# A graph layer's source gathers: chunks of 128 by 8 edges before, chunks of 127 by 8 with indices turned on chip after

## The edit

Chunks become 127 partitions by 8 edges: 98 full ones and a last one of 432 edges, 54 by 8. Each full gather fetches 127 rows; the eight gathers of the last chunk fetch 54, 56, 57, 60, 61, 62, 63 and 64 rows, and only the first 54 of each are used. The indices of all chunks come in as long rows, one chunk to a partition, are cast to float32, turned by TensorE (four transposes to a PSUM tile) and copied back into tiles that hold the indices of all chunks; the per-chunk loads of indices go. There are eight slots instead of six, the attributes of a chunk come in two loads (112 and 15 partitions), the gathers are written out without a loop, and the targets relative to the window's base are made once for all chunks.

```diff
@@ -33,36 +10,39 @@
 AX_X = mybir.AxisListType.X
 
 P = 128
+Q = 127
 K = 8
 HALF = 4
 W = 96
-SLOTS = 6
+SLOTS = 8
 LN_EPS = 1e-5
 
 
 def build_gnn(nc, x, src, dst, edge_attr, w_edge, b_edge, eps, w1, b1, w2, b2, out):
     N, F = x.shape
     E = src.shape[0]
-    CHUNK = P * K
+    CHUNK = Q * K
     FULL = E // CHUNK
     REST = E - FULL * CHUNK
-    KL = 6
-    PL = REST // KL
+    PL = REST // K
     CHUNKS = FULL + 1
     ROUNDS = FULL // SLOTS
-    assert PL * KL == REST and PL <= P and PL % 16 == 0 and CHUNKS <= P
+    BODY = Q - Q % 16
+    HEIGHTS = (54, 56, 57, 60, 61, 62, 63, 64)
+    assert PL * K == REST and 0 < PL <= min(HEIGHTS) and max(HEIGHTS) <= Q and CHUNKS <= P
+    IDX_GROUP = 4
     NB = -(-N // W)
     XT = N // P
     XREST = N - P * XT
     XGROUPS = XT // HALF
     PAIRS = (NB - 1) // 2
-    assert CHUNKS % 2 == 0
     assert XGROUPS * HALF == XT and SLOTS % 2 == 0 and 3 <= SLOTS and ROUNDS * SLOTS <= FULL
+    assert K % IDX_GROUP == 0 and IDX_GROUP * CHUNKS <= 512
     TAIL = N - W
 
     def shape_of(t):
 
-        return (PL, KL) if isinstance(t, int) and t == CHUNKS - 1 else (P, K)
+        return (PL, K) if isinstance(t, int) and t == CHUNKS - 1 else (Q, K)
 
     def within(t, low, high):
 
...
@@ -103,13 +83,16 @@
             return ctx.enter_context(nc.semaphore(name))
 
 
-        src_idx = [sb(f"src_idx{s}", [P, K], I32) for s in range(SLOTS)]
-        dst_idx = [sb(f"dst_idx{s}", [P, K], I32) for s in range(SLOTS)]
+        src_rows = sb("src_rows", [CHUNKS, CHUNK], I32)
+        src_rows_f = sb("src_rows_f", [CHUNKS, CHUNK])
+        dst_rows_f = sb("dst_rows_f", [CHUNKS, CHUNK])
+        src_all = sb("src_all", [P, CHUNKS * K], I32)
+        dst_all = sb("dst_all", [P, CHUNKS * K])
+        rel_all = sb("rel_all", [P, CHUNKS * K])
         attr = [sb(f"attr{s}", [P, K, F]) for s in range(SLOTS)]
         x_src = [sb(f"x_src{s}", [P, K, F]) for s in range(SLOTS)]
         attr_t = [sb(f"attr_t{h}", [F + 1, HALF * P]) for h in range(2)]
         msg = [sb(f"msg{m}", [P, K, F]) for m in range(2)]
-        dst_f = sb("dst_f", [P, K])
         dst_rel = sb("dst_rel", [P, K])
         onehot = sb("onehot", [P, K, W])
...
@@ -212,45 +200,45 @@
 
         CHECKS = 4
         CONSTS = 8
-        LAST_START = E - CHUNK
+        FILL = CHUNK - REST
         BASES = slice(P, P + CHUNKS)
 
         block = ctx.enter_context(nc.Block())
 
         @block.sync
         def _(sp):
-            def load(start, s, pc, kc):
-
-                n = pc * kc
-                sp.dma_start(src_idx[s][0:pc, 0:kc],
-                             src[bass.ds(start, n)].rearrange("(p k) -> p k", k=kc)).then_inc(src_loaded[s], 16)
-                sp.dma_start(dst_idx[s][0:pc, 0:kc],
-                             dst[bass.ds(start, n)].rearrange("(p k) -> p k", k=kc)).then_inc(dst_loaded[s], 16)
-                sp.dma_start(attr[s][0:pc, 0:kc, :],
-                             edge_attr[bass.ds(start, n), :].rearrange("(p k) f -> p k f", k=kc)
+            sp.dma_start(src_rows[0:FULL, :], src[0:FULL * CHUNK].rearrange("(t e) -> t e", e=CHUNK)
+                         ).then_inc(src_loaded, 16)
+            sp.dma_start(src_rows[FULL:CHUNKS, 0:REST], src[FULL * CHUNK:E].rearrange("(t e) -> t e", e=REST)
+                         ).then_inc(src_loaded, 16)
+            sp.dma_start(src_rows[FULL:CHUNKS, REST:CHUNK], src[E - FILL:E].rearrange("(t e) -> t e", e=FILL)
+                         ).then_inc(src_loaded, 16)
+
+            def load(start, s, pc):
+
+                body = min(pc, BODY)
+                sp.dma_start(attr[s][0:body, :, :],
+                             edge_attr[bass.ds(start, body * K), :].rearrange("(p k) f -> p k f", k=K)
                              ).then_inc(attr_loaded[s], 16)
+                if pc > body:
+                    sp.dma_start(attr[s][body:pc, :, :],
+                                 edge_attr[bass.ds(start + body * K, (pc - body) * K), :
+                                           ].rearrange("(p k) f -> p k f", k=K)
+                                 ).then_inc(attr_loaded[s], 16)
 
             for s in range(SLOTS):
-                load(s * CHUNK, s, P, K)
+                load(s * CHUNK, s, Q)
             with sp.Fori(1, ROUNDS) as i:
                 for s in range(SLOTS):
                     start = sp.snap(i * (SLOTS * CHUNK) + s * CHUNK)
 
-                    sp.wait_ge(gathered[s], i * (16 * K))
-                    sp.sem_inc(sp_steps, 1)
-
                     sp.wait_ge(turned, i * (2 * SLOTS) + (2 * (s - SLOTS) + 2))
                     sp.sem_inc(sp_steps, 1)
-
-                    sp.wait_ge(dst_taken, i * SLOTS + (s - SLOTS + 1))
-                    sp.sem_inc(sp_steps, 1)
-                    load(start, s, P, K)
+                    load(start, s, Q)
             for t in range(ROUNDS * SLOTS, CHUNKS):
                 s, u = t % SLOTS, t - SLOTS
-                sp.wait_ge(gathered[s], 16 * K * (t // SLOTS))
                 sp.wait_ge(turned, 2 * u + 2)
-                sp.wait_ge(dst_taken, u + 1)
-                load(t * CHUNK, s, *shape_of(t))
+                load(t * CHUNK, s, shape_of(t)[0])
 
@@ -258,37 +246,27 @@
             nc.gpsimd.iota(row_i[:], pattern=[[0, 1]], base=0, channel_multiplier=1).then_inc(iotas_made, 1)
             nc.gpsimd.iota(window_base_i[:], pattern=[[W, NB]], base=0, channel_multiplier=0).then_inc(iotas_made, 1)
 
-            def gather(s, pc, kc):
-
-                for k in range(kc):
+            pool.wait_ge(src_ready, K // IDX_GROUP)
+            for t in range(CHUNKS):
+                s = t % SLOTS
+                if t >= SLOTS:
+
+                    pool.wait_ge(added, 2 * (t - SLOTS) + 2)
+                for k in range(K):
+                    pc = HEIGHTS[k] if t == CHUNKS - 1 else Q
                     nc.gpsimd.indirect_dma_start(
                         out=x_src[s][0:pc, k, :], out_offset=None, in_=x,
-                        in_offset=bass.IndirectOffsetOnAxis(ap=src_idx[s][0:pc, k:k + 1], axis=0),
+                        in_offset=bass.IndirectOffsetOnAxis(ap=src_all[0:pc, t * K + k:t * K + k + 1], axis=0),
                     ).then_inc(gathered[s], 16)
-
-            for s in range(SLOTS):
-                pool.wait_ge(src_loaded[s], 16)
-                gather(s, P, K)
-            with pool.Fori(1, ROUNDS) as i:
-                for s in range(SLOTS):
-
-                    pool.wait_ge(added, i * (2 * SLOTS) + (2 * (s - SLOTS) + 2))
-
-                    pool.wait_ge(src_loaded[s], i * 16 + 16)
-                    pool.sem_inc(pool_steps, 1)
-                    gather(s, P, K)
-            for t in range(ROUNDS * SLOTS, CHUNKS):
-                s = t % SLOTS
-                pool.wait_ge(added, 2 * (t - SLOTS) + 2)
-                pool.wait_ge(src_loaded[s], 16 * (t // SLOTS + 1))
-                gather(s, *shape_of(t))
 
         @block.scalar
         def _(act):
 
             act.dma_start(dst_rows[0:FULL, :], dst[0:FULL * CHUNK].rearrange("(t e) -> t e", e=CHUNK)
                           ).then_inc(rows_loaded, 16)
-            act.dma_start(dst_rows[FULL:CHUNKS, :], dst[LAST_START:E].rearrange("(t e) -> t e", e=CHUNK)
+            act.dma_start(dst_rows[FULL:CHUNKS, 0:REST], dst[FULL * CHUNK:E].rearrange("(t e) -> t e", e=REST)
+                          ).then_inc(rows_loaded, 16)
+            act.dma_start(dst_rows[FULL:CHUNKS, REST:CHUNK], dst[E - FILL:E].rearrange("(t e) -> t e", e=FILL)
                           ).then_inc(rows_loaded, 16)
             for j, w in enumerate((w_edge, w1, w2)):
                 act.dma_start(w_in[j][:], w).then_inc(weights_loaded, 16)
@@ -300,6 +278,15 @@
             act.dma_start(x_rows[:], x[0:P * XT, :].rearrange("(p j) f -> p j f", j=XT)).then_inc(x_loaded, 16)
             act.dma_start(x_rest[0:XREST, :], x[P * XT:N, :]).then_inc(x_loaded, 16)
 
+
+            act.wait_ge(rows_loaded, 48)
+            nc.scalar.activation(dst_rows_f[:], dst_rows[:], ACT.Copy).then_inc(dst_floated, 1)
+            for g in range(K // IDX_GROUP):
+                act.wait_ge(dst_turned, g + 1)
+                nc.scalar.activation(
+                    dst_all[0:Q, :].rearrange("p (t k) -> p k t", k=K)[:, g * IDX_GROUP:(g + 1) * IDX_GROUP, :],
+                    tp[g][0:Q, 0:IDX_GROUP * CHUNKS].rearrange("p (k t) -> p k t", t=CHUNKS),
+                    ACT.Copy).then_inc(dst_ready, 1)
 
             act.wait_ge(eps_ready, 1)
             by_tile = sums_t[:, 0:P * XT].rearrange("f (p j) -> f j p", j=XT)
@@ -421,7 +408,16 @@
             nc.vector.tensor_copy(window_base[:], window_base_i[:]).then_inc(consts, 1)
 
 
-            dve.wait_ge(rows_loaded, 32)
+            dve.wait_ge(src_loaded, 48)
+            nc.vector.tensor_copy(src_rows_f[:], src_rows[:]).then_inc(src_floated, 1)
+            for g in range(K // IDX_GROUP):
+                dve.wait_ge(src_turned, g + 1)
+                nc.vector.tensor_copy(
```

(76 more changed lines are left out.)

## The program it belongs to

```python
ea = edge_attr @ W_edge.T + b_edge
msg = relu(x[src] + ea)
aggr = segment_sum(msg, dst, num_segments=6250)
h = (1.0 + eps) * x + aggr
h = relu(h @ W1.T + b1)
return layernorm(x + h @ W2.T + b2, eps=1e-5)
```

## Baseline

| what | value |
|---|---|
| median of 3 runs | 1001.45 us |
| the profiled execution's span | 998.1 us |
| PE (matmuls) busy | 743.6 us, 75% |
| DVE busy | 342.3 us, 34% |
| ACT busy | 249.5 us, 25% |
| POOL busy | 738.6 us, 74% |
| gathers, L264 on POOL | 782, 737.9 us, 944 ns each; idle before them 243.3 us, 237.7 us of it "issue" |
| chain that ended last | POOL x_src L264 66%, issue 23%, DMA 3%, PE 3% |
| DMA moved | 88.04 MB, mean 88 GB/s |
| granted TensorE clock by slice, in tenths | 9989975766757667566667576675766565776756 |

### One profiled run, no edit

The page is one execution under the profiler, slowest core; times in us unless marked ns, Lnnn a source line. Parts: engine busy times, 40 slices in busy tenths (PEclk is TensorE's granted clock), DMA queues, the critical chain, the costliest instruction groups (busy, mean ns, idle before and its releaser), DMA issues.

```text
span 998.1 us, 17779 instructions
## 1 busy us (share of the span) xinstructions
PE 743.6 (75%) x4358; PEld 687.2 (69%) x4359; DVE 342.3 (34%) x1007; ACT 249.5 (25%) x604; POOL 738.6 (74%) x789
## 2 busy tenths in 40 slices
PE   0378779687787786978787968778778778768794
PEld 0267668676687776867776867768777768667684
DVE  0136533333333333333333333333333333333333
ACT  0344313121222121322121312122212122212131
POOL 5777777777777777777777777777777777777772
PEclk9989975766757667566667576675766565776756
DMA  7235443333333333334333333333334333333321
GB/s 221 60 76 120 115 97 84 90 87 87 83 90 84 90 83 91 81 93 85 89 85 89 86 88 84 90 82 92 83 91 84 90 84 91 82 92 82 71 47 30
DMA packets 90199, 88.04 MB, mean 88 GB/s; under 512 B 64914, under 2 KB 64914, under 8 KB 90052
## 3 DMA queue, kind: packets, MB, share of 16 engines
q0 software_dynamic: 25024, 38.45, 19.1%
q1 hardware_dynamic: 42288, 39.22, 14.6%
q10 hardware_dynamic: 22868, 10.15, 4.1%
HBM read 84.13 MB, written 3.61 MB: 88 GB/s over the span
## 4 chain that ended last, share of the span: by engine, by line
POOL 66%; issue 23%; DMA 3%; PE 3%; ACTq 1%; ACT 1%; POOLq 1%; DVE 1%; DVEq 0%; SPq 0%
POOL x_src L264 66%; DMA x_rest<-in_x 2%; PE ep L628 1%; ACT sums_t L313 1%; PE win L636 1%; ACTq L291 0%; ACTq L294 0%; POOLq L278 0%; PE tp L601 0%; PE tp L620 0%; DMA x_src<-in_x,src_idx 0%; ACT attr_t L321 0%; ACTq L295 0%; POOLq L275 0%; DMA src_idx<-in_src 0%
## 5 line engine op out<-in xcount | busy, mean ns | idle before, releaser
L264 POOL DMA_INDIRECT x_src<-in_x,src_idx x782 | 737.9, 944 | 243.3 <-issue 237.7
L628 PE MATMUL ep<-w_edge_t,attr_t 97*128 97x96 f32 x1564 | 324.0, 392 | 24.1 <-ACT attr_t L321 23.9
L628 PEld LDWEIGHTS ep<-w_edge_t,attr_t 97*128 97x128 f32 x1564 | 302.3, 297 | 53.9 <-ACT attr_t L321 53.6
L463 DVE TENSOR_TENSOR msg<-ep,x_src 128x384 f32<-128x384 f32 x196 | 100.8, 551 | 513.0 <-DMA x_src<-in_x,src_idx 426.8
L636 PE MATMUL win<-onehot,msg 128*96 128x96 f32 x1564 | 235.8, 334 | 2.4 <-DVE onehot L476 2.4
L636 PEld LDWEIGHTS win<-onehot,msg 128*96 128x96 f32 x1564 | 228.3, 248 | 2.6 <-ACT msg L330 2.6
L343 ACT ACTIVATE std<-mean_var,ln_eps 96x1 f32<-96x1 f32 x98 | 28.9, 295 | 671.1 <-DVE mean_var L508 657.6
L644 PE MATMUL hid<-sums_t,w_t 96*96 x196 | 48.0, 335 | 177.2 <-DVE sums_t L483 177.2
L644 PEld LDWEIGHTS hid<-sums_t,w_t 96*96 96x96 f32 x196 | 29.5, 198 | 196.7 <-issue 196.7
L620 PE MATMUL tp<-ident,attr 128*96 128x128 f32 (+1 forms) x782 | 139.8, 339 | 2.4 <-issue 2.4
L620 PEld LDWEIGHTS tp<-ident,attr 128*96 128x96 f32 (+1 forms) x782 | 113.9, 159 | 5.0 <-issue 2.5
(11 more groups left out here) (49 smaller groups left out, 83.4 us busy)
## 6 DMA issues: line engine op xcount, KB each, us to landing
attr<-in_edge_attr SPq DMA_DIRECT2D x97, 384.0 KB, 3.3
x_src<-in_x,src_idx POOLq DMA_INDIRECT x782
x_win<-in_x ACTq DMA_DIRECT2D x98, 36.0 KB
out<-y ACTq DMA_DIRECT2D x98, 36.0 KB
x_rows<-in_x ACTq DMA_DIRECT2D x1, 2304.0 KB
src_idx<-in_src SPq DMA_DIRECT2D x97, 4.0 KB
dst_idx<-in_dst SPq DMA_DIRECT2D x97, 4.0 KB, 1.8
dst_rows<-in_dst ACTq DMA_DIRECT2D x1, 388.0 KB
```

The source lines that it names most:

```text
L264: nc.gpsimd.indirect_dma_start(out=x_src[s][0:pc, k, :], out_offset=None, in_=x, in_offset=bass.IndirectOffsetOnAxis(ap=src_idx[s][0:pc, k ...
L463: nc.vector.tensor_tensor(msg[s % 2][0:pc, k0:k1, :], ep[h][0:pc, 0:(k1 - k0) * F].rearrange("p (k f) -> p k f", f=F), x_src[s][0:pc, k0:k ...
L628: last = nc.tensor.matmul(ep[h][0:pc, j * F:j * F + F], attr_t[h][:, j * P:j * P + pc], w_edge_t[:], start=True, stop=True)
```

## Forecast, written ahead of the run

The prediction took GpSimd's gathers as the bound: 792 at 1.10 us (0.14 us saved on each), 12.6 us of start, 15.5 us of tail and 3 us outside the span made 903 us, range 745 to 1012.

## On the chip

Run time went up by 168.8%.

The changed kernel takes 2693.1 us (median of 4, 2692.1 to 2694.0) against 1001.5 us before: ratio 2.688, 95% interval 2.685 to 2.692. It is 1692 us slower; the prediction was 903 us, range 745 to 1012.

The account below looks back on a forecast made before the run.

Parts of the forecast that it names:

- GpSimd bounds the kernel: GpSimd's gathers: 782 issued without a real wait from 6.62 us, each 0.944 us plus a 0.30 us gap, TensorE behind.
- if the rows then go to fewer shares, the work per share shrinks: Each gather's fixed 0.80 us: 127 is prime, so fewer than 16 shares might cut it; estimate 0.14 us a gather.
- bounds of "nothing" and TensorE's pace: Limits of the gain from fewer shares: none, or TensorE's 99 chunks at 5.75 us after 57 us, about 640 us.
- The estimate of 0.14 us less for each gather: GpSimd's gathers: a modest part of the fixed 0.80 us saved, giving 792 gathers at 1.10 us.
- The sum as written: Whole kernel: 792 times 1.10 us, 12.6 us start, 15.5 us tail and 3 us outside the span, given as 903 us.
- A row is worth about 1.1 ns: Gather time per row, from 112-row gathers at 0.925 us against 0.944: -1 us for 127 rows, -0.5 us for short ones.
- no row prices it: Effect of fewer shares on a gather's fixed 0.80 us: no profile row was said to give its size.
- The strongest case for a slower kernel: Gather cost independent of shares, start and ten more gathers outweighing the pauses: 1007 us; slower in all was given 0.38.
- GpSimd loses the longer pauses, 1.04 us instead of 0.30: GpSimd between gathers: unrolling removes 16 longer pauses, one every 60 us, for -12 us.
- The later start: First gather waits for long rows, a cast, eight transposes and two copies: 6 us, with 12.6 us of start in the sum.
- the ten gathers more: GpSimd issues 792 gathers instead of 782, a sure cost of about +12.5 us.
- Even on one engine that is hidden by eight slots: DMA landing: some 4 us of engine work per gather, even on one engine, stays hidden behind eight slots.

## Afterwards

### Why the prediction was wrong

The cause of the 1692 us is the gathers' height. Divide the height of an indirect DMA into as many equal shares as it allows, up to 16: GpSimd's time for the DMA goes by the rows in one share. 128 rows are 16 shares of 8 and take 0.944 us; 127 is prime, so it is one share, and takes 2.55 us. The changed kernel's last chunk, whose gathers have other heights, gives the steps between: 1.11 us for 57 rows (3 shares of 19), 1.27 us for 62 (2 of 31), 1.67 us for 61 (1 of 61), but 0.93 us for 64 (16 of 4). From 19 rows in a share on, one more row in it costs 13.3 ns. With the height alone put back to 128 in the changed kernel it took 1019.7 us; with the height alone made 127 in the kernel before it took 2684.6 us. Of the loss, 1269 us are longer gathers and 417 us are pauses between them, which were gone (2277.3 us) when the memory set aside for GpSimd's DMA descriptors was doubled from 16384 to 32768 bytes of each partition.

Point by point:

- "GpSimd bounds the kernel" was right, before and after: its gathers are 66% of the chain before and 75% after.
- The step that failed: "if the rows then go to fewer shares, the work per share shrinks", with bounds of "nothing" and TensorE's pace. The forecast saw that 127 has no equal shares, and took fewer shares for less work. It is the reverse: the time follows the rows per share. A gather of 122 rows (2 shares of 61) and one of 61 rows (1 share) both took 1.67 us. The estimate of 0.14 us less for each gather was 1.6 us more. (The sum as written, 792 times 1.10 us and 31.1 us, comes to 902 us, and with 1.244 less 0.14 us for a gather to 905 us; the 903 us lie between.)
- "A row is worth about 1.1 ns" and "no row prices it" used one reading of the one price that was there and left out the other. The 112-row gathers took about 0.925 us and the 128-row ones 0.944. Divided by 16 rows in all that is 1.1 ns; but both are 16 shares, of 7 and of 8 rows, so it can as well be 19 ns for one more row per share. By that reading 127 rows in one share cost 0.944 + 119 x 0.019 = 3.2 us. Measured were 2.55 us, the slope being 13.3 ns where it is straight. The two readings agree for every gather of the kernel before and differ by 2.3 us for the new one. The 19 ns are no firm price, as gathers with 4 to 8 rows in a share scatter between 0.92 and 0.96 us, but a rival of "slower, above 2500 us" could have been written from these rows.
- The strongest case for a slower kernel, that shares do not matter, was put at 1007 us. The changed kernel with its height put back to 128 rows comes close to that case, and took 1019.7 us. 12 us of that difference are a term that does not exist: "GpSimd loses the longer pauses, 1.04 us instead of 0.30". It came from the chain of the kernel before, whose pieces around one such pause are:

```profile
171.60 0.06 POOL x_src L264
171.66 0.05 issue
171.70 0.04 POOLq L277
171.74 0.04 issue
171.79 0.02 POOLq L278
171.81 1.04 issue
172.85 0.94 POOL x_src L264
```

  The same stretch in the timeline:

```profile
171.60 0.94 POOL L264 DMA_INDIRECT x_src<-in_x,src_idx  x1 [0.30 <-issue]
...
172.85 0.94 POOL L264 DMA_INDIRECT x_src<-in_x,src_idx  x1 [0.30 <-issue]
```

  The gather is at work until 172.54 us and the gap is the usual 0.30 us. The chain went over to the sequencer's instructions at the loop's turn and called the rest of the gather "issue"; the loop cost nothing.
- The later start was put at 12.6 us for the first gather and came at 10.54; the ten gathers more, put at 12.5 us, cost 14.4 us with the height back at 128 rows (11.3 us of busy time and 3.1 us of gaps), of which some 1.2 us are the uneven heights of the last chunk.
- "Even on one engine that is hidden by eight slots" was right about landing (6.9 us in the median; VectorE waited 2181.6 us on gathers in the kernel after only because GpSimd issued them late) and left out that the memory for descriptors can hold GpSimd up. With 16384 bytes of each partition set aside for them GpSimd paused once for every eight gathers of 127 rows, 417 us in all; with 24576 or 32768 bytes it never did.

The packets of the last chunk show the shares of the table. 45 packets of 1536 bytes are the 16, 15 and 14 shares of 4 rows for 64, 60 and 56 rows, and 9 of 2688 are the nine shares of 7 rows for 63. Larger shares come in packets of at most 11 rows: the three shares of 19 rows for 57 as 3 of 4224 bytes and 3 of 3072 (11 and 8 rows), the two of 31 for 62 as 4 of 4224 and 2 of 3456 (11 and 9). The times go with them: they rise from 1.11 to 2.55 us in the order of the rows per share (19, 31, 61, 127), two heights with 61 rows per share (61 and 122) take the same 1.67 us, and all heights with 4 to 8 stay at 0.92 to 0.96 us.

### What to carry to other kernels

For an indirect DMA like these gathers, look at the largest divisor of its height that is at most 16 (the number of equal shares) before looking at the height: 64 rows took 0.93 us, 61 took 1.67; 128 took 0.944, 127 took 2.55. Rounding up and throwing the extra row away took 1673 us off this kernel. When two sizes of the kernel before are used for a slope, write down every count that differs between them (rows, rows per share), and price the new size by each; where the prices part, both are rivals. A long "issue" piece in a chain is a pause only if the timeline shows the engine idle there.

### What the runs showed of the hardware

- Fewer shares do not mean fewer packets. GpSimd's queue carried 25472 packets with 128 rows, 88192 with 122 and 163456 with 127: 32, 112 and 208 for each full gather, and 48 on average for the eight of the last chunk. In bytes, 784 x 127 x 384 and 477 x 384 for the last chunk are 38.4 MB of rows, and 44.45 MB were moved. The 6.0 MB over are what 4 bytes for each row, 15 times over, come to (784 x 127 x 15 x 4 = 5.97 MB); with 122 rows the 2.7 MB over fit 61 times 4 bytes, 14 times over (2.68 MB). The sizes of the packets in the trace bear this out: beside 8636 packets of 4224 bytes and 794 of 2304 (11 and 6 rows) the kernel with 127 rows has 129476 of 44 bytes and 11782 of 24 (11 and 6 times 4 bytes), close to 15 times as many. So it looks as if there were always 16 shares of one length, with 4 bytes in place of a row where a share has no rows; which of the engines carried a packet the trace does not say. That this is also why GpSimd's time goes by the rows in one share is argued; no run separates it.
- With gathers of 127 rows GpSimd paused once for every eight of them with 16384 or 18432 bytes of each partition for descriptors, and never with 24576 or 32768; with 122 or 128 rows it never paused with 16384. The first pause came before the 8th gather with 16384 bytes and before the 9th with 18432. More memory by an eighth made the kernel slower by 54 us (2747.6 us, one execution, against 2693.1 us), more by a half took 416 us off.
- The transposes that turn the index rows were cheap: the first gather of the kernel with 127 rows started at 10.54 us against 6.62 us, with the load, a cast of 0.69 us, eight transposes and two copies in between.
